# Attention walk: the source logits are copied to a fixed place by ScalarE before VectorE adds them

## The diff under test

The additions of VectorE no longer read the ring. ScalarE gets a third stage with a lag of 2: it loads the ring place and the number of groups needed into registers, waits for that group, and copies the four source logits of each edge to a fixed buffer `source` with two halves. VectorE loses those two register loads and the wait, and waits for ScalarE's copy instead. The stages on ScalarE run in the order copy of the transposed one-hot, exponential, copy of the source logits.

```diff
+        source = st.sbuf("source", [P, 2, GE, H])
...
+            def bring_source(s, u, ring):
+                place = tables.place_of(act, s)
+                needed = tables.groups_needed(act, s)
+                act.wait_ge(landed, needed)
+                after(act, source_added, s - 1)
+                act.activation(source[:, u % 2, :, :], rows[:, ds(place, 1), :, D:W1H].rearrange("p o g h -> p (o g) h"),
+                               ACT.Copy).then_inc(source_brought, 1)
+
...
-            steps(act, (1, 3), (copy_turned, exponent))
+            act.wait_ge(tables.loaded, tables.count)
+            steps(act, (1, 3, 2), (copy_turned, exponent, bring_source))
...
             def add_source(s, u, ring):
                 dve.wait_ge(parts_summed, s + 1)
-                place = tables.place_of(dve, s)
-                needed = tables.groups_needed(dve, s)
-                dve.wait_ge(landed, needed)
-                dve.tensor_tensor(z[:, u % 2, :, :], rows[:, ds(place, 1), :, D:W1H].rearrange("p o g h -> p (o g) h"), node_logits[:, u % 2, :, 0:H], ALU.add
+                dve.wait_ge(source_brought, s + 1)
+                dve.tensor_tensor(z[:, u % 2, :, :], source[:, u % 2, :, :], node_logits[:, u % 2, :, 0:H], ALU.add
                                   ).then_inc(source_added, 1)
```

More of the change, by code:

```diff
@@ L2199, in attend @@
         gathers_begun, table_ready, hot_ready, turned, turned_copied, logit_ready, parts_summed, \
-            source_added, bent, z_ready, p_ready, rows_weighted, landed, freed, \
+            source_added, bent, z_ready, p_ready, rows_weighted, landed, freed, source_brought, \
             product_ready, added = (st.sem(n) for n in (
@@ L2203, in attend @@
                 "source_added", "bent",
-                "z_ready", "p_ready", "rows_weighted", "landed", "freed", "product_ready", "added"))
+                "z_ready", "p_ready", "rows_weighted", "landed", "freed", "source_brought",
+                "product_ready", "added"))
         block = st.stack.enter_context(nc.Block())
```

## What the kernel has to compute

```python
h = (x @ W).reshape(N, H, C)                       # H = 4, C = 64
a_src = jnp.einsum('nhc,hc->nh', h, att_src)
a_dst = jnp.einsum('nhc,hc->nh', h, att_dst)
e = leaky_relu(a_src[src] + a_dst[dst], negative_slope=0.2)
m = segment_max(e, dst)
p = exp(e - m[dst])
denom = segment_sum(p, dst)
out = segment_sum(p / (denom[dst] + 1e-16) * h[src], dst)
```

## Baseline

| | us |
|---|---|
| median of 3 runs | 4905.63 (4905.13 to 4907.28) |
| profiled execution, its own time | 4909.85 |
| its span in the profile | 4908.1 |
| VectorE busy | 2761.5 (56%) |
| ScalarE busy | 1428.2 (29%) |
| TensorE busy, matmuls | 3376.2 (69%) |
| attention walk, the exponentials' line | 440 steps, 91.8 busy |

### Its profile

How to read it: one execution, slowest core, us unless ns; L and a number is a source line. 1 busy time by engine, 2 the same in 40 slices (tenths; PEclk the granted TensorE clock), 3 DMA queues, 4 the chain that set the end, 5 groups by cost and what they waited for, 6 DMA issues and landing times. The chain is left out here.

```text
span 4908.1 us, 83381 instructions
## 1 busy us (share of the span) xinstructions
PE 3376.2 (69%) x14437; PEld 2522.6 (51%) x14438; DVE 2761.5 (56%) x8421; ACT 1428.2 (29%) x3192; POOL 2498.7 (51%) x2504
## 2 busy tenths in 40 slices
PE   3676777669996569836770577777777777736583
PEld 1444444437775459825660355555555555526583
DVE  5333333338887745578992555555555555568455
ACT  1333333335553346522220111111111111102362
POOL 4777777745443533305775444444444444415442
PEclk8777777779997579969995555555555555555797
DMA  5333333330001233241000222222222222212446
GB/s 177 104 104 105 105 105 105 103 105 10 14 14 29 100 104 97 81 140 32 3 3 15 67 64 65 66 63 63 65 65 64 64 66 63 65 34 100 121 124 202
DMA packets 260084, 377.73 MB, mean 77 GB/s; under 512 B 94738, under 2 KB 194343, under 8 KB 259756
## 3 DMA queue, kind: packets, MB, share of 16 engines
q0 software_dynamic: 105312, 262.64, 18.7%
q1 hardware_dynamic: 144092, 112.44, 8.1%
q10 hardware_dynamic: 10608, 1.88, 0.3%
HBM read 295.16 MB, written 81.08 MB: 77 GB/s over the span
## 5 line engine op out<-in xcount | busy, mean ns | idle before, releaser
L458 POOL DMA_INDIRECT att_rows<-projected,att_picked x782 | 761.5, 974 | 860.3 <-SPq L2240 641.2
L2355 PE MATMUL att_part<-att_weighted,att_hot 128*128 128x260 f32 x1760 | 906.8, 671 | 1.9 <-DVE att_weighted L2305 1.9
L563 PE MATMUL agg_part<-agg_rows,agg_hot 128*128 x1760 | 693.5, 536 | 311.4 <-ACT agg_rows L513 152.6
L458 POOL DMA_INDIRECT agg_rows<-normed,agg_picked x782 | 747.2, 955 | 282.4 <-issue 217.5
L563 PEld LDWEIGHTS agg_part<-agg_rows,agg_hot 128*128 128x128 f32 x1760 | 407.2, 256 | 597.3 <-issue 544.1
L2338 PEld LDWEIGHTS att_ps_logit<-att_table,att_hot_turned 128*128 128x128 f32 x880 | 220.5, 311 | 707.2 <-issue 707.2
L2355 PEld LDWEIGHTS att_part<-att_weighted,att_hot 128*128 128x128 f32 x1760 | 517.3, 324 | 88.6 <-DVE att_weighted L2305 3.6
L513 ACT ACTIVATE agg_rows<-agg_rows,agg_group_weight 128x256 f32<-128x256 f32 x782 | 354.9, 501 | 669.3 <-DMA agg_rows<-normed,agg_picked 669.3
L535 DVE TENSOR_TENSOR sums<-sums,agg_part 128x257 f32 x440 | 186.8, 425 | 632.9 <-PE agg_part L563 630.9
L2338 PE MATMUL att_ps_logit<-att_table,att_hot_turned 128*128 x880 | 259.9, 369 | 388.6 <-DVE att_z L2297 387.5
L2285 DVE TENSOR_TENSOR att_z<-att_rows,att_node_logits 128x8 f32<-128x8 f32 x440 | 73.6, 167 | 625.5 <-issue 592.1
(11 more groups left out here) (361 smaller groups left out, 6625.0 us busy)
## 6 DMA issues: line engine op xcount, KB each, us to landing
mix_experts_rows<-slots SPq DMA_DIRECT2D x110, 258.0 KB
mix_sum_got<-results SPq DMA_DIRECT2D x28, 896.0 KB
agg_rows<-normed,agg_picked POOLq DMA_INDIRECT x782
att_rows<-projected,att_picked POOLq DMA_INDIRECT x782
projected<-attention_sums SPq DMA_DIRECT2D x7, 910.0 KB
nodes<-x SPq DMA_DIRECT2D x7, 896.0 KB, 12.6
normed<-nodes SPq DMA_DIRECT2D x7, 896.0 KB, 5.5
conv_x_in<-x SPq DMA_DIRECT2D x49, 128.0 KB
```

The costliest lines, as they stand in the source:

```text
L458: pool.indirect_dma_start(rows[:, half * U + u, g, 0:width], None, source, bass.IndirectOffsetOnAxis(picks.picked[:, at, u * GE + g:u * GE ...
L563: last_mm = pe.matmul(part[u % 2][:, :], hot[:, u % HOT, g, :], rows[:, ds(place, 1), g, :].rearrange("p o d -> p (o d)"), start=(g == 0), ...
L2355: mm = pe.matmul(part[u % 2][:, :], hot[:, u, g, :].bitcast(F32), weighted[:, u % WRING, g, :], start=(g == 0), stop=(g == GE - 1))
```

## Forecast, written ahead of the run

The chain was taken to move from VectorE's loads to ScalarE's exponential, loads and copy; 440 steps at 0.23 to 0.4 us save 100 to 175 us, gather waits return 10 to 20: 4905.6 minus 115, 4790 us, range 4690 to 4890.

## On the chip

The kernel needs nearly the same time, 0.16% more.

The changed kernel takes 4912.22 us (median of 20 runs, 4905.69 to 4916.81), against 4904.64 us before (median of 20 runs beside it, 4899.98 to 4908.59). The ratio is 1.0016, with a 95% interval from 1.0009 to 1.0022: slower by about 0.16%, or 7.6 us. The forecast was 4790 us.

A forecast was written before the change was run, and what follows sets the result against it.

The forecast's parts named there:

- Two loads of 0.45 us: ScalarE, after its exponential: two register loads at about 0.45 us each bring 3404.21 to 3405.11, before the source copy.
- The hand-over to VectorE: From the end of ScalarE's source copy to VectorE's addition: costs 0.12 us, as from subtraction to exponential.
- the forecast 0.23 us: Saving per attention-walk step: the addition starts at 3405.44 instead of 3405.67, in 440 steps.
- The hope that loads might overlap the exponential: ScalarE: if its two loads overlap the exponential, the saving is up to 0.4 us a step.
- The rival of slower loads on ScalarE: Loads of 0.65 us start the addition 0.17 us later, about 4980 us; slower by over 0.2% had chance 0.13.
- such a result: Kernel time within 0.2% of the time before the change: chance 0.07.
- the rest of the step: The remainder of the step, from the addition to the next subtraction, was claimed to stay unchanged.
- TensorE permits this: TensorE's work, 3404.13 to 3406.93, takes 2.8 us of a step of about 3.6 us, leaving room for the saving.
- Waits for landed gathers may take 10 to 20 us back: Earlier waits for landed gathers, now on ScalarE, may cost 10 to 20 us of the saving.

## Looking back

### Why the prediction was wrong

**The main cause of the outcome.** The change took two register loads from VectorE, whose queue set the step, and put them on ScalarE behind the exponential. There they stand in a loop: addition, bend, weighing, subtraction, exponential, two loads, source copy, addition. From the start of the exponential to that of the source copy 1.42 us pass and from copy to addition 0.31 us (means of the trace), 1.73 us in all. In the kernel before, VectorE's own loads let the addition start 1.78 us after the exponential's start. The two legs are the same within 0.04 us, so what VectorE gained ScalarE took. With nothing but these two loads moved ahead of the exponential the kernel took 4389.37 us, 523 us less than the changed kernel's 4912.22; with one load more behind the exponential it took 5179.11 us, 267 us more. The higher clock that TensorE was granted in the faster kernel is not the reason: there a step took 2.54 us at the 1.2 GHz level and 2.47 us at the 2.4 GHz level, against 3.69 us at the 1.2 GHz level in the changed kernel.

**"Two loads of 0.45 us" was the step that failed.** The forecast divided VectorE's idle 1.35 us ahead of the addition by three loads and priced ScalarE's two at 0.90 us. But the idle time before an instruction is only what no busy instruction covers: the first of the three loads started at 3403.46, while the weighing still ran (3403.12 to 3403.81). From load to load it is 0.71 us on VectorE and 0.62 us on ScalarE. The stretch from the exponential's end to the start of the source copy was forecast at 0.90 us and measured at 1.21 us (1.42 from start to start, less 0.21): 1.2 us for the two loads, less 0.2 us that they lie under the exponential, and 0.2 us for the instructions that carry the copy's waits, which the forecast had left out. The hand-over to VectorE was right: 0.10 us in the timeline against 0.12.

So the addition was forecast 1.44 us after the exponential's start and came 1.73 us after it. The saving was counted from a single step, in which the kernel before took 1.67 us for this leg; its mean over the walk was 1.78 us. Against that mean 0.04 us of the forecast 0.23 us were left.

**The hope that loads might overlap the exponential** bore little. They do begin 7 ns after it starts, and so lie under it for 0.2 us, but in the step shown they still end 1.0 us after its end. The other half of the hope is that ScalarE, idle 1.7 us before each exponential, might run ahead to the loads. It doesn't: in 237 of 378 steps the exponential itself carries the wait for the subtraction, and in all 237 the next register instruction began 5 to 7 ns after the exponential's start. The Trainium skill, "Perfetto Trace Analysis", section "DVE / Act Engine Instruction (TENSOR_ADD, Activation, etc)", has the sequencer ready for the next instruction once this one is pushed into the wait queue, before its semaphores are satisfied. By that rule the loads of these steps would have run in the idle 1.7 us. This trace shows otherwise for ScalarE, and the measurement decides; why they did not run ahead was not tried.

**The rival of slower loads on ScalarE** had the right mechanism. The forecast let a load cost 0.65 us there, which put the time at 4980 us. By the same sum the two sides meet at 0.57 us a load, and the measured 0.62 us would have made a step 0.11 us longer. They all but cancelled because the leg before the change was 0.11 us longer on the average than in the step that the sum started from; the forecast gave such a result a chance of 7%. Nothing ties the two sides to each other; that they came out so nearly equal is a coincidence.

**The last 7.6 us.** A second small term was missed, as the forecast let the rest of the step stay. With its two neighbours gone, the load of the ring place for the weighing has an address instruction of its own in every step, where seven of eight steps had none (48 of 380 had one before, every one has it after). The weighing starts 1.135 us after the addition instead of 1.054. From addition to exponential the step grew by 0.057 us (1.909 to 1.966), from exponential to addition it shrank by 0.042 us (1.776 to 1.734). The walk grew by 0.018 us a step, 7.8 us in all, and the kernel lost 7.6. No run took this term away by itself; it is read from the traces.

**"TensorE permits this"** held, but its 2.8 us of work in a step were no floor: with the loads moved a step took 2.49 us with TensorE's matmuls as long as before, and 2.39 us on the average with loads and copy ahead of the exponential. In these two the granted clock of the walk rose from 0.50 to 0.80 and 0.84, from the 1.2 GHz level throughout to a mixture of it with the 2.4 GHz level; TensorE's work came every 2.5 and 2.4 us there in place of every 3.7 us.

**"Waits for landed gathers may take 10 to 20 us back"** did not come true. The idle time that the profile puts down to landed groups grew from 28.4 us in 21 steps to 100.6 us in 83 steps. But from exponential to source copy it is 1.42 us in these 83 steps and 1.42 us in the others, so the wait ended while the loads were still running and cost nothing.

### What to carry to other kernels

Price a register load by the distance from one to the next in the instruction records, not by the idle time that the profile shows before the next operation, as part of it hides under a running instruction. When work moves to an engine with plenty of idle time, ask behind which wait it is queued. An instruction behind the wait that closes the loop costs its full length, and the same instruction ahead of it can hide in the idle time: 4912 us against 4389 us for two loads moved by one place. An engine that is 20% busy over the walk can stand in the loop that sets the step, as ScalarE does here, and an engine whose idle time is called "issue" can be the limit, as VectorE was before.

### What the runs showed of the hardware

- A load of one table value into a register is 0.28 us on ScalarE and 0.30 us on VectorE, but with the register operations around it and the bounds check it takes 0.62 and 0.71 us of the engine's queue. One added load cost 0.61 us a step on ScalarE and 0.66 us on VectorE.
- On VectorE the queue runs ahead of the arithmetic: the load at 3403.46 began 0.35 us into a weighing of 0.69 us. The idle time before an operation therefore leaves out part of the work of the loads ahead of it.
- On ScalarE the queue did not run ahead of an exponential whose wait was unmet: in 237 steps the next register instruction began 5 to 7 ns after the exponential's start.
- A semaphore wait does not lengthen the record of the instruction that carries it. The Trainium skill, "Perfetto Trace Analysis", section "Sequencer-only Instruction (DRAIN, etc)", says that the profiler reports only the execution of such an instruction and not its semaphore wait; the trace agrees: in the other 141 of 378 steps a register instruction ahead of the exponential carries the wait for the subtraction, and it is recorded at 35 ns where ScalarE is idle for 1.7 us.
- TensorE's granted clock was 0.50 (the 1.2 GHz level) over a walk in steps of 3.67 us, and 0.84 (a mixture of it with the 2.4 GHz level) over one in steps of 2.39 us with the same matmuls. TensorE was busy 1224.82 of 1613 us in the first and 805.25 of 1048 us in the second; the matmuls of the products took 671 and 477 ns on the average.
